# Products of a recommender's field pairs: the eight blocks of a unit laid side by side

**Profiler page.** How to read it: one execution, slowest core, us unless ns; L and a number is a source line. 1 busy time by engine, 2 the same in 40 slices (tenths; PEclk the granted TensorE clock), 3 DMA queues, 4 the chain that set the end, 5 groups by cost and what they waited for, 6 DMA issues and landing times.

```text
span 285.7 us, 5670 instructions
## 1 busy us (share of the span) xinstructions
PE 220.9 (77%) x2332; PEld 187.4 (66%) x2332; DVE 147.2 (52%) x217; ACT 170.3 (60%) x363; POOL 166.1 (58%) x133
## 2 busy tenths in 40 slices
PE   2999970894857372799949996894999399859996
PEld 2433410884847272798839995783999288749995
DVE  2872403579182326999914039992220789803001
ACT  2366662899943000399997129999630699977002
POOL 4777877788797306898777779887777000000000
PEclk9999995597886857599998999997799989969999
DMA  6999984655422530000000000000000000000000
GB/s 167 279 260 278 281 230 103 150 182 133 124 105 96 153 120 25 9 0 12 12 15 16 14 14 0 7 7 14 12 15 14 2 0 0 0 0 0 0 0 0
DMA packets 29857, 20.33 MB, mean 71 GB/s; under 512 B 4449, under 2 KB 28641, under 8 KB 29362
## 3 DMA queue, kind: packets, MB, share of 16 engines
q1 hardware_dynamic: 25746, 18.03, 22.2%
q0 software_dynamic: 4096, 2.11, 4.4%
HBM read 11.74 MB, written 8.39 MB: 70 GB/s over the span
## 4 chain that ended last, share of the span: by engine, by line
POOL 43%; SPq 16%; issue 12%; PE 12%; DMA 8%; ACT 7%; DVE 2%; POOLq 0%
POOL emb L340 42%; SPq L268 8%; DMA corrS<-cross_scratch_quarter 5%; PE pair L628 3%; PE acc L676 3%; SPq L296 2%; SPq L291 2%; ACT T L385 2%; SPq L280 2%; SPq L243 2%; DMA emb<-tbl_in,idx 2%; POOL VS L348 2%; ACT E L360 1%; PE acc L688 1%; ACT T L387 1%
## 5 line engine op out<-in xcount | busy, mean ns | idle before, releaser
L340 POOL DMA_INDIRECT emb<-tbl_in,idx x128 | 161.5, 1262 | 41.1 <-issue 38.5
L628 PE MATMUL pair<-E,z 128*128 128x128 f32 x512 | 75.8, 309 | 36.9 <-ACT T L388 19.4
L628 PEld LDWEIGHTS pair<-E,z 128*128 128x128 f32 x512 | 69.4, 218 | 41.7 <-issue 24.5
L360 ACT COPY E<-ET 32x256 f32<-32x256 f32 x60 | 40.2, 670 | 45.8 <-DVE ET L495 45.2
L385 ACT COPY T<-sg 64x128 f32<-64x128 f32 x128 | 49.1, 384 | 13.9 <-PE sg L639 8.2
L505 DVE TENSOR_TENSOR z<-ET 128x256 f32<-128x256 f32 x64 | 39.9, 670 | 0.2
L517 DVE COPY T<-pair 64x256 f32<-64x256 f32 x32 | 18.9, 591 | 39.8 <-PE sg L639 28.5
L676 PE MATMUL acc<-T,VX 128*128 128x128 f32 x256 | 33.2, 293 | 6.9 <-DVE VX L482 6.9
L676 PEld LDWEIGHTS acc<-T,VX 128*128 128x128 f32 x256 | 32.1, 208 | 7.7 <-DVE VX L482 7.1
L509 DVE TENSOR_TENSOR z<-ET 128x512 f32<-128x512 f32 x32 | 35.5, 1110 | 0.0
L494 DVE STREAM_TRANSPOSE ET<-emb 128x256 f32<-128x256 f32 x16 | 6.8, 427 | 46.1 <-DMA emb<-tbl_in,idx 46.0
(11 more groups left out here) (87 smaller groups left out, 196.8 us busy)
## 6 DMA issues: line engine op xcount, KB each, us to landing
cross_scratch<-T SPq DMA_DIRECT2D x8, 512.0 KB, 5.7
w<-L_rec_W_in SPq DMA_DIRECT2D x8, 256.0 KB, 5.5
emb<-tbl_in,idx POOLq DMA_INDIRECT x128, 2.7
cross_scratch<-T SPq DMA_DIRECT2D x8, 256.0 KB, 5.5
corrX<-cross_scratch SPq DMA_DIRECT2D x4, 512.0 KB
cross_scratch_quarter<-corrX SPq DMA_DIRECT2D x4, 256.0 KB, 3.5
cross_scratch_quarter<-corrX SPq DMA_DIRECT2D x8, 128.0 KB, 3.3
corrX<-cross_scratch SPq DMA_DIRECT2D x4, 256.0 KB
```

Of the source, the lines that this page charges most:

```text
L340: pool.indirect_dma_start(out=emb[:, t % EMB_RING, f * D:(f + 1) * D], out_offset=None, in_=tables[f][:, :], in_offset=bass.IndirectOffset ...
L360: nc.scalar.copy(view(E, ring * UB * Q * F + q * F, [[Q * F, UB], [QTR, 4], [1, QTR]], (lo, hi)), view(ET, u * UB, [[1, UB], [EXT * BB, 4] ...
L628: last = nc.tensor.matmul(pair_ps[s][c][0:PAIRS, b * Q * F:(b + 1) * Q * F], z[:, ring, bb, s * PAIRS:(s + 1) * PAIRS], E[:, ring, bb, :], ...
```

**Starting point.**

| what | us |
|---|---|
| device time, median of 3 (283.25 to 285.43) | 284.95 |
| span of the profiled execution | 285.7 |
| busy: TensorE matmul, weight load | 220.9, 187.4 |
| busy: VectorE, ScalarE, GpSimd | 147.2, 170.3, 166.1 |
| first gather of tile 2 issued on the chain of waits | 114.29 |
| last gather of tile 3, start of its landing time and length | 220.55, 2.28 |
| most gathers: busy, then idle before the next | 0.94, 0.30 |

**Task.**

```python
e = jnp.stack([tbl_0[ids[:, 0]], ..., tbl_31[ids[:, 31]]], axis=1)   # (512, 32, 32)
x = e
for W in (W0, W1):                                # (1024, 128), (4096, 128)
    z = jnp.einsum('bhd,bmd->bhmd', e, x).reshape(b, n * prev, k)
    x = jnp.einsum('bpd,pj->bjd', z, W)
    res.append(x)
z = jnp.sum(jnp.concatenate(res, axis=1), axis=-1)             # (512, 256)
h = jnp.concatenate([z, dense_ctx], axis=1)
h = relu(h @ W_top1 + b_top1); h = relu(h @ W_top2 + b_top2); y = h @ W_top3
```

**Change tried.**

`z` and `z2` change from block-major to pair-major: the eight blocks of a unit lie side by side for each pair. The loops of the products and of the two copies into `z2` are reordered, so that the innermost runs over the eight blocks, in the operands and in the result. A block's weights are then read with a step of eight elements, 32 bytes. `E` and the moving operand stay as they are.

```diff
-        z = sb("z", [P, 2, UB, 2 * PAIRS])
-        z2 = sb("z2", [P, 2, UB, 2 * F])
+        z = sb("z", [P, 2, 2 * PAIRS, UB])
+        z2 = sb("z2", [P, 2, 2 * F, UB])
...
-                e = view(ET, u * UB, [[1, UB], [EXT * BB, 4], [BB, QTR]])
-                nc.scalar.copy(view(z2, ring * UB * 2 * F + F, [[2 * F, UB], [QTR, 4], [1, QTR]]), e)
-                nc.scalar.activation(view(z2, ring * UB * 2 * F, [[2 * F, UB], [QTR, 4], [1, QTR]]), e, ACT.Square)\
+                e = view(ET, u * UB, [[EXT * BB, 4], [BB, QTR], [1, UB]])
+                nc.scalar.copy(view(z2, (ring * 2 + 1) * F * UB, [[QTR * UB, 4], [UB, QTR], [1, UB]]), e)
+                nc.scalar.activation(view(z2, ring * 2 * F * UB, [[QTR * UB, 4], [UB, QTR], [1, UB]]), e, ACT.Square)\
...
-                o, zo = u * UB, ring * UB * 2 * PAIRS + s * PAIRS
+                o, zo = u * UB, (ring * 2 + s) * PAIRS * UB
                 for v in range(2):
                     eo = (2 * s + v) * EXT * BB + o
-                    nc.vector.tensor_tensor(view(z, zo + v * QPAIRS, [[2 * PAIRS, UB], [QTR, ROT], [1, QTR]]),
-                                            view(ET, eo, [[1, UB], [0, ROT], [BB, QTR]]),
-                                            view(ET, eo + BB, [[1, UB], [BB, ROT], [BB, QTR]]), ALU.mult)
+                    nc.vector.tensor_tensor(view(z, zo + v * QPAIRS * UB, [[QTR * UB, ROT], [UB, QTR], [1, UB]]),
+                                            view(ET, eo, [[0, ROT], [BB, QTR], [1, UB]]),
+                                            view(ET, eo + BB, [[BB, ROT], [BB, QTR], [1, UB]]), ALU.mult)
                 eo = 2 * s * EXT * BB + o
-                nc.vector.tensor_tensor(view(z, zo + OWN, [[2 * PAIRS, UB], [QTR, QTR], [1, QTR]]),
-                                        view(ET, eo, [[1, UB], [BB, QTR], [0, QTR]]),
-                                        view(ET, eo + EXT * BB, [[1, UB], [0, QTR], [BB, QTR]]), ALU.mult)\
+                nc.vector.tensor_tensor(view(z, zo + OWN * UB, [[QTR * UB, QTR], [UB, QTR], [1, UB]]),
+                                        view(ET, eo, [[BB, QTR], [0, QTR], [1, UB]]),
+                                        view(ET, eo + EXT * BB, [[0, QTR], [BB, QTR], [1, UB]]), ALU.mult)\
...
-                                                z[:, ring, bb, s * PAIRS:(s + 1) * PAIRS], E[:, ring, bb, :],
+                                                z[:, ring, s * PAIRS:(s + 1) * PAIRS, bb], E[:, ring, bb, :],
...
-                                sg_ps[c][row:row + F, b * Q * HALF:(b + 1) * Q * HALF], z2[:, ring, bb, g * F:(g + 1) * F],
+                                sg_ps[c][row:row + F, b * Q * HALF:(b + 1) * Q * HALF], z2[:, ring, g * F:(g + 1) * F, bb],
```

More of the change, by code:

```diff
@@ L372, in spread_half @@
                                    view(ET, 2 * s * EXT * BB + u * UB, [[1, UB], [EXT * BB, 2], [BB, QTR]], (lo, hi)))
[L373 to L376, removed]
+                e = view(ET, 2 * s * EXT * BB + u * UB, [[EXT * BB, 2], [BB, QTR], [1, UB]])
+                columns = (ring * 2 * F + s * HALF) * UB
+                nc.scalar.copy(view(z2, columns + F * UB, [[QTR * UB, 2], [UB, QTR], [1, UB]]), e)
+                last = nc.scalar.activation(view(z2, columns, [[QTR * UB, 2], [UB, QTR], [1, UB]]), e, ACT.Square)
                 if s == 1:
```

**Estimate beforehand.** The prediction took GpSimd's gathers for tiles 2 and 3, stalled by VectorE's products, to bound the kernel from 114.3 to 222.8 us. It summed 285 - 7.5 - 2 + 2 = 277.5, said 277 us, range 267 to 291.

**Effect.** Run time went up by 6.4%.

The changed kernel takes 303.25 us (301.85 to 303.63, 3 runs) against 284.95 us before: a ratio of 1.064, 95% interval 1.055 to 1.073. It is slower by 18.3 us, and outside the stated range. The tables are of the profiled executions, 301.8 us and 285.7 us long. In the runs beside the experiments a span is some 2 us under its device time, so the profiled execution before was 2 to 3 us longer than its median run. Beside the experiments the kernel before took 284.03 us (282.68 to 284.55, the 3 fast ones of 7 runs); the 4 slow ones, 287.15 to 290.45 us, enter no comparison.

The account below looks back on a forecast made before the run.

Parts of the forecast that it names:

- a column perhaps twice as dear, mostly hidden behind the matmul; I add 2 us: TensorE's weight loads, read with a step: each column perhaps twice as dear, mostly hidden behind the matmul, adding 2 us.
- The way to slower that the prediction named: TensorE's stepped weight columns cost 1.74 ns, adding 14 us per tile; TensorE bounds, about 294 us; slower overall had chance 0.23.
- GpSimd as held back while VectorE multiplies: Gathers of tiles 2 and 3: 26 of 106 us are stalls under VectorE's products, which so lie on the path.
- reads in eights as shortening the products: VectorE's products: contiguous reads at 1.12 ns per element give 510 and 797 ns, 1.27 us less per unit.
- For the stalls 7.5 us had been counted: Gathers of tiles 2 and 3: 10 us less multiplying over eight units removes about 7.5 us of stall.
- the last tile, for which 2 us had been counted: Last tile: shorter products and ScalarE's shorter copies give perhaps 2 us.

**Why the prediction was wrong.**

**What made the kernel slower.** Reading the weights with a step of 32 bytes doubles the time of a 128-column load: 16 pair loads in a row take 3.88 us instead of 1.86, and the matmuls behind them wait. With that step alone put into the pair matmuls of the old kernel, the time rose from 284.03 to 300.51 us; with the whole change but the pair weights read from neighbouring elements, it fell to 269.04 us (both kernels mix the sums of blocks and serve for timing alone). The whole change took 303.25 us.

**The step that failed: "a column perhaps twice as dear, mostly hidden behind the matmul; I add 2 us".** The step in question is the price put on loading weights with a step. Its first half came true: a load's record grew from 211 to 334 ns, and its pace from 116 to 240 ns. But that was luck in part, for it was read from a load of 32 columns with a step that took 137 ns, and the squares' loads of 32 columns without a step took 127 ns in the same trace. The second half was wrong, and the trace of the kernel before said so:

```profile
177.30 1.86 PEld L628 LDWEIGHTS pair<-E,z 128*128 128x128 f32 x16
177.30 2.05 PE L628 MATMUL pair<-E,z 128*128 128x128 f32 x16
```

16 loads took 1.86 us and their 16 matmuls 2.05 us, so the loads already filled nearly all the time of the matmuls. With next to no slack, a doubling comes out in full. A tile has 128 such loads, and 128 x 0.124 us is 16 us a tile. TensorE was indeed busy for 57.5 us a tile with the step and for 41.7 without, the rest of the change being in both. Of that 12.7 us show in the length of a tile (57.5 against 44.8 us), because without the step TensorE waits some 3 us a tile for other engines. On the whole kernel the pairs' step cost 34 us beside the new products (303.25 against 269.04 us), and not 2.

**The way to slower that the prediction named was nearly right.** It was that a column with a step costs 1.74 ns, which adds 107 ns to each load and 14 us to a tile, and makes TensorE the bound, at about 294 us. The measured extra is 124 ns a load, and TensorE became the bound. The 294 us does not follow from the 14: added to the 43 to 45 us that TensorE was busy in a tile before, they give 57 to 59 us, as measured, and three such tiles from 121 to 124 us on with 8 us for the last MLP make some 303 to 306 us. How the prediction came to 294 us it does not say. That a stepped column costs what a further element costs VectorE is shown by no run.

**The gain was real, and larger than forecast.** The prediction read GpSimd as held back while VectorE multiplies, and reads in eights as shortening the products. Both came out in kind, though ScalarE's two copies changed with the products, and no run parts the two. The 256-element product fell from 669 to 415 ns (510 forecast), the 512-element one from 1114 to 680 ns (797 forecast); a further element costs (680 - 415) / 256 = 1.04 ns instead of 1.74. For the stalls 7.5 us had been counted. In fact the 64 gathers of tiles 2 and 3 were busy 88.0 us before and 64.6 us after, so over 23 us of stall went, nearly all of it. The copy into the squares' buffer went from 647 to 405 ns, and the last tile, for which 2 us had been counted, took 46.3 us instead of 49.5 with contiguous pair weights. In the time of that kernel 15.0 us of this show (269.04 against 284.03 us), for there a tile of 45 us is set by TensorE and ScalarE and no longer by the gathers.

**Where the gain went.** It went off the path. In the changed kernel the last gather is issued at 194.80 us instead of 220.55, but TensorE does not come to the last tile until 236.44 us. That is why the parts do not add up: the step costs 16.5 us alone, the rest of the change saves 15.0 us alone, and together they cost 18.3 us. Once TensorE paces the tiles at 57 us, what VectorE, ScalarE and GpSimd do within a tile no longer counts: with the step and the old products, stalls of 8.53 and 8.82 us included, the kernel took 300.51 us, no more than with the new products.

**What the squares pay.** Their weights, 32 columns, are read with the same step. With the step on the pairs alone a tile took TensorE 56.6 us, with the squares' step too 57.2 to 57.8 us. In a row, 64 of these loads take 1.14 us instead of 0.94, and a tile has four such rows: under 1 us a tile, a small part.

The jump of the load time between steps of 8 and of 16 bytes agrees with what the Trainium skill says of memory lines: the page SBUF — State Buffer, in its section on the DMA port swizzle, gives SBUF lines of 16 bytes, full bandwidth where at least two accesses fall in one line, and a penalty for each access to a new one. By it the step of 8 bytes should be free, and the runs show 1.96 against 1.86 us for 16 loads, nearly so. The same passage of the Trainium skill says that one can stride for free as far as 4 fp32 elements; a step of four took 3.81 us, so here the free step ends before that.

**What to carry to other kernels.**

Where loads and matmuls alternate at nearly the same pace, a load has no slack, and what a layout adds to it lengthens TensorE's work in full, here by 16 us a tile: compare the length of a run of loads with that of the matmuls beside it before calling a load hidden. Keep neighbouring columns of fp32 weights at most 8 bytes apart: here 16 loads took 1.96 us with a step of two elements, 3.81 and 3.88 us with steps of four and eight, and 1.86 us without one. A layout that serves the writer of a buffer and harms its reader should be priced on the engine that reads most often: here the 6 products of a unit, 2.6 us, feed 32 loads, which the step lengthened by 4 us.

**What the runs showed that was not expected.**

The gathers' stalls did not shrink in proportion to the products. A unit of products went from some 4.4 us to 2.6 us, but the time that the 64 gathers lost beyond 0.945 us each went from 27.6 us to 3.9 us (the sum over all that took longer than 1.05 us). The timeline of the kernel before shows two of the long ones, and the instruction of VectorE that each waits out:

```profile
109.64 6.64 DVE L488 TENSOR_TENSOR VO<-VO,corrO 128x2048 f32<-128x2048 f32 x2 [7.65 <-DMA corrS<-cross_scratch_quarter]
...
114.29 2.83 POOL L340 DMA_INDIRECT emb<-tbl_in,idx  x1 [0.15 <-issue]
...
119.92 8.50 POOL L340 DMA_INDIRECT emb<-tbl_in,idx  x1 [0.30 <-issue]
...
126.32 1.27 DVE L509 TENSOR_TENSOR z<-ET 128x512 f32<-128x512 f32 x1
```

The gather of 8.50 us ends 0.83 us after the last product under it (at 127.59 us), and so does the one of 8.91 us (178.38 and 179.21 us). The gather of 2.83 us lies beside no product, but beside the two additions that correct the weights `VO`, 3.3 us each on average, and it ends 0.84 us after them. The changed kernel has the same additions and the same 2.83 us again, and among its products one long gather, of 2.47 us, is left. The additions read both inputs as neighbouring elements, so reading neighbours does not by itself spare a gather.

The Trainium skill (the page SBUF — State Buffer, section on SBUF's two separate sides) has VectorE and GpSimd take turns at a shared pair of ports, which VectorE takes for instructions with two SBUF inputs too, against GpSimd instructions that read SBUF; its section on who interferes with whom reports transfers that such products did not stall. The kernel before shows stalls beside them, of 8.50 and 8.91 us in single gathers; these gathers do read SBUF, for their indices lie in `idx`. But in the changed kernel gathers at 0.96 us ran beside the same kind of instruction, so in this case it hangs on more than the kind of instruction, on its access pattern or its length. The additions, long and contiguous, speak for the length; it stays open all the same, for no run had the new order of reads with the old length, or the other way round, and none left ScalarE's two copies in their old order.
